# Sharing the first layer norm between VectorE and GpSimd in an eight-core mixer and feed-forward kernel

## The chip, the cores and the metric

The kernel runs on the 8 cores of one Trainium2 chip. Each core computes one of the 8 sequences of the batch (2048 tokens, 2048 features) on its own, with all weights, and no core talks to another. The metric is device time in microseconds (us) of the slowest core.

## The reference, cut to what matters

```python
x = x + _layernorm(attn(_layernorm(x)))     # attn: in/gate projections, conv, scan, out projection
x = x + _layernorm(ffn(_layernorm(x)))      # ffn: gate, up and down projections
...
def _layernorm(x, axis=-1, eps=1e-5):
    m = jnp.mean(x, axis=axis, keepdims=True)
    v = jnp.var(x, axis=axis, keepdims=True)
    return (x - m) / jnp.sqrt(v + eps)
...
proj = hidden_states @ in_proj_w.T          # 2048 -> 4096
gate = jax.nn.sigmoid(hidden_states @ gate_proj_w.T)
```

What is touched here is the first `_layernorm(x)`, whose result feeds `proj` and `gate`, and of it the first half of the tokens.

## The kernel before, in words

Features lie on partitions, tokens along the free axis. The 2048 features are 16 tiles of 128 (`NDC`, index d or k); the tokens are two halves of 1024 (`TH`), and the first half is taken as two quarters of 512 (`TS`). Each engine runs its own program, written out by hand in program order, and the engines meet at semaphores. There is no scheduler: what stands first in an engine's program goes first, and a wait holds everything behind it on that engine.

The part at issue is the start, `head()` in the programs of TensorE, ScalarE and VectorE. For quarter q:

- SyncE loads x into `xh` (f32, 128x512 a tile). Quarter 0 comes in eight transfers, quarter 1 in four, which SyncE issues after the first weight block `wB0` has landed.
- VectorE casts each tile to bf16 (`xbf`, two buffers), ScalarE squares it (`xsq`), and TensorE multiplies both by a matrix of 1/2048 (`head_stat`, L481 and L484), which leaves mean and mean square of every token on all partitions. `xbf` has two buffers, so VectorE and TensorE take turns.
- ScalarE and VectorE turn these into the inverse deviation `rh` and its product with the mean `mrh` (`inv_std`, `mean_rstd`).
- VectorE then normalizes the 16 tiles one after the other (`apply_head`, L1049): per tile a product `tmph = xh * rh` (L1052, f32 and bf16 in, bf16 out) and, after a wait for it, a difference `ln = tmph - mrh` (L1055, all bf16). Both operands of both lie in SBUF. Each raises the semaphore `v_ln0` by one.
- TensorE multiplies weight block 0 with tile k of the quarter as soon as `v_ln0` says that tile k is there (L501 and L513), for `proj` and for `gate` (`head_mm`, L489), two matmuls of 128x512 a tile. Tiles are taken in the order of k.

TensorE's order in the head is: statistics of quarter 0; block 0 with quarter 0; statistics of quarter 1; block 1 with quarter 0; block 0 with quarter 1, tile by tile; block 1 with quarter 1. After it comes stage B, in which two products of 32 matmuls each (`gemm`, L471) run for every one of 32 channel blocks, and the other engines do the convolution and the scan on what they leave.

GpSimd's program (`gpsimd_program`) issues the weight transfers through its own queue (L297). Before the transfer of block 2 it waits for the last transfer of quarter 1 (`x1_in[3]`); behind it, it loads `dtc` (L299), waits for that, and makes three small copies `dtx<-dtc` (L282, 128x128 bf16). Block 3's transfer waits for TensorE's first finished gate product (`t_gt`).

Of the kernel before, what the change touches and what calls it, by code (L numbers as in the profile page):

```python
# [9 lines left out]
BF16 = mybir.dt.bfloat16  # L10
# [8 lines left out]
NDC = D // 128  # L19
NCC = INNER // 128  # L20
NIC = FI // 128
TH = 1024
TS = 512
# [19 lines left out]

FIN_V = (9, 11, 13, 15)
FIN_S = (0, 1, 2, 3, 4, 5, 6, 7, 8, 10, 12, 14)


ITEM_B = (0, 48)
# [12 lines left out]
def build_nc():  # L61
# [18 lines left out]
    with st:  # L80
        def sem(nm):
            return S_(nc.semaphore(nm))
# [26 lines left out]
        s_mh = sem("s_mh")  # L109
        v_mh = sem("v_mh")  # L110
        v_ln0 = sem("v_ln0")

        s_sq = sem("s_sq")
        v_as = sem("v_as")
# [47 lines left out]
        RB = COMB + 65536  # L162
        RC = RB + 32768

        def at(nm, off, n, dt):
            return nc.alloc_sbuf_tensor_at(nm, [128, n], dt, offset=off)
# [22 lines left out]
        ln1 = at("ln1", RA, NDC * TH, BF16)  # L189
# [13 lines left out]
        xh = at("xh", COMB, 2 * NDC * TS, F32)  # L203
        xbf = at("xbf", RB, 2 * TS, BF16)
        xsq = at("xsq", RB + 2048, 2 * TS, BF16)
        rh = at("rh", RB + 4096, TH, BF16)
        mrh = at("mrh", RB + 6144, TH, BF16)
# [2 lines left out]
        xsq1 = at("xsq1", RC, NDC * TS, BF16)  # L210
        tmph = at("tmph", RB + 16384, 2 * TS, BF16)


        cbuf = at("cbuf", RC, 2 * TH, F32)
        Xb = at("Xb", RC + 8192, 4 * TH, BF16)
# [32 lines left out]
        def sub512(buf, j):  # L248
            return buf[:, j * TS:(j + 1) * TS]
# [21 lines left out]
        def n_win(n):  # L271

            return 16 * (n // 3 + 1)


        def gpsimd_program(g):
            def dt_weights(h, cc):

                i = NCC * h + cc
                if i >= 16:  # L280
                    g.wait_ge(t_dt, i - 15)
                g.tensor_copy(bass.AP(dtx, (cc % 16) * 128, [[16 * 128, 128], [64, 2], [1, 64]]),  # L282
                              bass.AP(dtc, 2 * cc, [[2 * NCC, 128], [1, 2], [0, 64]])
                              ).then_inc(g_dtx, 1)

            def stage_b(h):
                for cc in range(NCC):
                    n = ITEM_B[h] + cc
                    if n == 0:
                        g.wait_ge(x0_in[6], 16)  # L290
                    elif n == 2:
                        g.wait_ge(x1_in[3], 16)
                    if cc >= 3:
                        g.wait_ge(t_gt, NCC * h + cc - 2)
                    elif h == 1:
                        g.wait_ge(t_o, 14 + cc)
                    g.dma_start(wB[n % 3][:, :], wig_h[cc]).then_inc(w_in[n % 3], 16)  # L297
                    if n == 2:
                        g.dma_start(dtc[:, :], dtw_h).then_inc(dtw_in, 16)  # L299
                        g.wait_ge(dtw_in, 16)  # L300
                        dt_weights(0, 0)
                        dt_weights(0, 1)
                    if n >= 2:
                        dt_weights(h, cc)

            def stage_c(h):
                for d in range(NDC):
                    n = ITEM_C[h] + d
                    if d < 3:
                        g.wait_ge(t_gt, NCC * h + 30 + d)  # L310
                    else:
                        g.wait_ge(t_o, NDC * h + d - 2)
                    g.dma_start(wC[n % 3][:, :], wo_h[d]).then_inc(w_in[n % 3], 16)

            def stage_d(h):
                for i in range(NIC):
                    n = ITEM_D[h] + i
                    if i >= 3:
                        g.wait_ge(t_u, NIC * h + i - 2)
                    elif h == 0:  # L320
                        g.wait_ge(t_o, NDC + 14 + i)
                    else:
                        g.wait_ge(t_d, 14 + i)
                        g.wait_ge(wd8_out[(13 + i) % 3], 16 * ((13 + i) // 3 + 1))
                    g.dma_start(wD[n % 3][:, :], wgu_h[i]).then_inc(w_in[n % 3], 16)  # L325

            def stage_e0():
                for d in range(NDC):
                    n = ITEM_E[0] + d
                    if d < 3:  # L330
                        g.wait_ge(t_u, 46 + d)
                    else:
                        g.wait_ge(t_d, d - 2)
                        g.wait_ge(wd8_out[d % 3], 16 * (d // 3))
                    g.dma_start(wE[n % 3][:, :], wd_h[d]).then_inc(w_in[n % 3], 16)

            def identity():
                g.wait_ge(v_fin, 3 * NDC)
                g.memset(idone[:, :], 1.0).then_inc(g_id, 1)
                g.wait_ge(g_id, 1)  # L340
                g.affine_select(out=ident[:, :], in_=idone[:, :], pattern=[[-1, 128]],
                                compare_op=ALU.is_equal, fill=0.0, base=0,
                                channel_multiplier=1).then_inc(g_id, 1)

            def stage_e1():
                g.wait_ge(wd8_out[0], 16 * 6)
                g.wait_ge(wd8_out[1], 16 * 5)
                g.wait_ge(wd8_out[2], 16 * 5)
                for j in range(2 * NDC):
                    n = ITEM_E[1] + j  # L350
                    if j < 3:
                        g.wait_ge(t_u, NIC + 46 + j)
                    else:
                        g.wait_ge(t_d, NDC + j - 2)
                    g.dma_start(wE[n % 3][:, :], wd8_h[j % NDC]).then_inc(w_in[n % 3], 16)

            stage_b(0)
            stage_c(0)
            stage_b(1)
            stage_c(1)  # L360
            stage_d(0)
            stage_e0()
            stage_d(1)
            identity()
            stage_e1()


        def sync_program(y):
# [84 lines left out]
            for d in range(NDC):  # L453
                if d in FIN_V:
                    y.wait_ge(v_fin, 3 * 2 * NDC + FIN_V.index(d) + 1)
                else:
                    y.wait_ge(s_fin, FIN_S.index(d) + 1)
                y.dma_start(out_h[d * 128:(d + 1) * 128, TH + 768:2 * TH],
# [8 lines left out]
        def tensor_program(t):  # L467
# [9 lines left out]
            def head_stat(s, d, p_m, p_q):  # L477
# [7 lines left out]
                         sub512(xsq, d % 2) if s == 0 else sub512(xsq1, d),  # L485
                         start=(d == 0), stop=(d == NDC - 1)).then_inc(t_sth, 1)

            def head_mm(pair, w, k, off, sub):
                return t.matmul(P[pair][:, sub * TS:(sub + 1) * TS],  # L489
                                w[:, off + k * 128:off + (k + 1) * 128],  # L490
                                ln1[:, k * TH + sub * TS:k * TH + (sub + 1) * TS],
                                start=(k == 0), stop=(k == NDC - 1))

            def head():
                t.wait_ge(v_set, 3)
                for d in range(NDC):
                    head_stat(0, d, P[2], P[3])

                t.wait_ge(w_in[0], n_win(0))
                for k in range(NDC):  # L500
                    t.wait_ge(v_ln0, 2 * (k + 1))  # L501
                    head_mm(0, wB[0], k, 0, 0)
                    head_mm(2, wB[0], k, D, 0)

                for d in range(NDC):
                    head_stat(1, d, P[0], P[1])
                t.wait_ge(w_in[1], n_win(1))
                for k in range(NDC):
                    head_mm(1, wB[1], k, 0, 0)
                    head_mm(3, wB[1], k, D, 0)  # L510

                for k in range(NDC):
                    t.wait_ge(v_ln0, 2 * (NDC + k + 1))  # L513
                    a = head_mm(0, wB[0], k, 0, 1)
                    b = head_mm(2, wB[0], k, D, 1)
                a.then_inc(t_in, 1)
                b.then_inc(t_gt, 1)
                for k in range(NDC):
                    c = head_mm(1, wB[1], k, 0, 1)
                    e = head_mm(3, wB[1], k, D, 1)  # L520
                c.then_inc(t_in, 1)
                e.then_inc(t_gt, 1)
# [175 lines left out]
            def x2_mm(d):  # L698
                if d >= 6:
                    if d - 6 in FIN_V:  # L700
                        t.wait_ge(v_fin, 3 * 2 * NDC + FIN_V.index(d - 6) + 1)
                    else:
                        t.wait_ge(s_fin, FIN_S.index(d - 6) + 1)
                t.matmul(fin_bank(d), ident[:, :], of_pass(x2all, 1, d), start=True, stop=False)
# [74 lines left out]
        def scalar_program(s):  # L779
# [182 lines left out]
            def stage_e1():  # L962
                for j in range(2 * NDC):
# [18 lines left out]
                    if j == NDC:  # L982
# [5 lines left out]
                        of_pass(r_b, 1), s_m, v_m)  # L988
                for d in FIN_S:
                    s.wait_ge(t_fin, d + 1)  # L990
# [16 lines left out]
        def vector_program(v):  # L1007
# [39 lines left out]
                v.wait_ge(v_set, 7)  # L1047

            def apply_head(q):  # L1049
                for d in range(NDC):  # L1050
                    i = NDC * q + d
                    v.tensor_mul(sub512(tmph, d % 2), sub512(xh, i), sub512(rh, q)  # L1052
                                 ).then_inc(v_ln0, 1)
                    v.wait_ge(v_ln0, 2 * i + 1)
                    v.tensor_sub(ln1[:, d * TH + q * TS:d * TH + (q + 1) * TS],  # L1055
                                 sub512(tmph, d % 2), sub512(mrh, q)).then_inc(v_ln0, 1)

            def head():
                setup()
# [347 lines left out]
```

## Time and profile before

| | us |
|---|---|
| median of 3 runs | 3479.22 |
| lowest, highest | 3477.59, 3480.35 |
| the profiled execution | 3477.96 |
| its span, first to last instruction, slowest core | 3476.4 |
| spans of the other seven cores | 3464.5 to 3474.8 |
| TensorE busy | 3406.3 (98%) |
| VectorE busy | 1333.3 (38%) |
| ScalarE busy | 866.3 (25%) |
| GpSimd busy | 198.8 (6%) |

The span is that of one core in one execution; the time of the execution is 1.6 us longer. TensorE is busy for nearly all of it. The idle time that it has lies mostly in the first slice: in the page's row of 40 slices TensorE's first digit is 6, and nearly all others are 9. All rows below are of the slowest core.

### The profile page before, as it was taken

What the parts mean: (1) busy time and instruction counts of PE and PEld (TensorE: products, weight loads), DVE (VectorE), ACT (ScalarE), POOL (GpSimd) and SP (SyncE); (2) the same over time, 40 slices, a digit from 0 to 9 for tenths busy, and PEclk for the clock granted to TensorE, in tenths of its full rate; (3) what the DMA queues carried; (4) which work ended last, traced back from release to release, by engine and by line L of the source; (5) the groups of instructions that cost most, each with busy time, mean ns of one, the idle gap of its engine ahead of it and who ended that gap; (6) DMA issues with size and microseconds to landing.
All of it is one profiled execution on the core that took longest, in us unless ns stands there. A gap on an engine that the chain in (4) does not pass through costs nothing.

```text
span 3476.4 us, 40228 instructions; the slowest of 8 cores (3464.5 to 3476.4 us)
## 1 busy us (share of the span) xinstructions
PE 3406.3 (98%) x16428; PEld 1613.0 (46%) x16428; DVE 1333.3 (38%) x1390; ACT 866.3 (25%) x851; POOL 198.8 (6%) x311
## 2 busy tenths in 40 slices
PE   6999999999999997999999999999999999999999
PEld 2444444444444443444444444444444444446667
DVE  6777675537777755132343220111122200100115
ACT  3555552235555411022111100000110000001112
POOL 0111100001111000000000000000000000000000
PEclk9999999999999998999999999999999999999999
DMA  6444447634333475433565336544356743331116
GB/s 148 73 75 76 76 77 183 157 73 73 73 73 73 79 153 118 57 37 37 83 96 77 37 37 83 78 79 71 35 76 99 125 42 37 37 52 46 55 59 203
DMA packets 72006, 279.66 MB, mean 80 GB/s; under 512 B 8208, under 2 KB 10384, under 8 KB 59536
## 3 DMA queue, kind: packets, MB, share of 16 engines
q0 software_dynamic: 34704, 188.78, 38.6%
q1 hardware_dynamic: 37120, 88.32, 7.8%
q8 instruction: 132, 2.16, 0.2%
q14 instruction: 50, 0.41, 0.0%
HBM read 528.74 MB, written 37.75 MB: 163 GB/s over the span
## 4 chain that ended last, share of the span: by engine, by line
PE 94%; DVE 3%; DMA 2%; issue 1%; ACT 0%; SPq 0%; DVEq 0%; ACTq 0%
PE P L471 82%; PE P L740 9%; DMA xr<-x 2%; PE P L533 1%; DVE tmph L1052 1%; DVE ln L1055 0%; DMA xh<-x 0%; DVE attn L1182 0%; PE P L489 0%; DVE cbuf L1086 0%; DVE acc_q L1035 0%; PE P L589 0%; DVE acc_s L1031 0%; PE P L608 0%; PE P L606 0%
## 5 line engine op out<-in xcount | busy, mean ns | idle before, releaser
L471 PE MATMUL P<-ln,wB 128*128 128x512 bf16 x3968 | 866.9, 379 | 0.4 <-DVE mr_b L1013 0.4
L471 PE MATMUL P<-ln,wD 128*128 128x512 bf16 x3072 | 663.9, 379 | 0.0
L471 PE MATMUL P<-attn,wD 128*128 128x512 bf16 x3072 | 663.5, 379 | 0.0
L471 PEld LDWEIGHTS P<-ln,wB 128*128 128x128 bf16 x3968 | 388.2, 98 | 469.1 <-issue 1.5
L1204 DVE SCALAR_TENSOR_TENSOR fuse<-P,usc_s,gtmp 128x1024 bf16<-128x1024 f32 x96 | 123.2, 1284 | 1061.3 <-PE P L471 1061.3
L471 PEld LDWEIGHTS P<-ln,wD 128*128 128x128 fp8e4 x3072 | 300.6, 98 | 363.8 <-issue 2.3
L471 PEld LDWEIGHTS P<-attn,wD 128*128 128x128 fp8e4 x3072 | 300.6, 98 | 363.1 <-issue 1.1
L471 PE MATMUL P<-comb,wC 128*128 128x512 bf16 x2048 | 446.8, 381 | 7.6 <-ACT attn L897 7.6
L1086 DVE SCALAR_TENSOR_TENSOR cbuf<-P,chanv_s,cbuf 128x1023 f32<-128x1023 f32 (+2 forms) x192 | 246.1, 1282 | 235.5 <-ACT cbuf L849 221.7
L740 PE MATMUL P<-fuse,wE 128*128 128x256 bf16 (+1 forms) x2304 | 333.8, 308 | 0.0
L471 PE MATMUL P<-fuse,wE 128*128 128x512 bf16 x1536 | 331.7, 379 | 0.0
L929 ACT ACTIVATE gtmp<-P,gsc_s 128x1024 bf16<-128x1024 f32 x96 | 107.0, 1114 | 895.7 <-PE P L471 895.7
L471 PEld LDWEIGHTS P<-comb,wC 128*128 128x128 bf16 x2048 | 200.8, 98 | 253.3 <-issue 14.7
L740 PEld LDWEIGHTS P<-fuse,wE 128*128 128x128 fp8e4 x2304 | 225.4, 98 | 108.3
L471 PEld LDWEIGHTS P<-fuse,wE 128*128 128x128 fp8e4 x1536 | 150.3, 98 | 181.2
L804 ACT ACTIVATE sqb<-attn 128x1024 f32<-128x1024 bf16 x60 | 63.3, 1055 | 314.8 <-DVE attn L1182 241.6
L1035 DVE TENSOR_TENSOR acc_q<-acc_q,sqb 128x1024 f32<-128x1024 f32 x90 | 110.3, 1225 | 50.3 <-ACT sqb L804 50.3
L849 ACT ACTIVATE cbuf<-P,chanv_s 128x1024 f32<-128x1024 f32 x64 | 77.0, 1204 | 205.9 <-PE P L471 185.6
L325 POOL DMA_DIRECT2D wD<-wgu x96 | 50.7, 528 | 1306.4 <-PE P L471 1290.4
L1031 DVE TENSOR_TENSOR acc_s<-acc_s,ff 128x1024 f32<-128x1024 f32 x14 | 17.2, 1225 | 255.9 <-ACT ff L957 255.9
L857 ACT ACTIVATE Xb<-cbuf 128x1024 bf16<-128x1024 f32 x64 | 67.4, 1053 | 146.0 <-DVE cbuf L1094 73.8
L57 ACT ACT_TABLE_LOAD x79 | 101.4, 1283 | 2.5 <-PEq L62 1.1
(124 smaller groups left out, 1656.4 us busy)
## 6 DMA issues: line engine op xcount, KB each, us to landing
wB<-wig POOLq DMA_DIRECT2D x64, 1024.0 KB, 9.0
wD<-wgu POOLq DMA_DIRECT2D x96, 512.0 KB, 8.4
wE<-wd POOLq DMA_DIRECT2D x48, 768.0 KB, 5.6
wC<-wo POOLq DMA_DIRECT2D x32, 1024.0 KB, 10.9
xf<-x SPq DMA_DIRECT2D x32, 512.0 KB, 10.2
xr<-x SPq DMA_DIRECT2D x64, 256.0 KB, 6.4
wd<-wE SPq DMA_DIRECT2D x16, 768.0 KB, 3.5
x2scr<-attn SPq DMA_DIRECT2D x32, 256.0 KB, 6.8
```

The source lines that it names most:

```text
L57: return eng.add_instruction(mybir.InstLoadActFuncSet(name=nc.get_next_instruction_name(), act_func_set_id=idx, ins=[], outs=[]))
L325: g.dma_start(wD[n % 3][:, :], wgu_h[i]).then_inc(w_in[n % 3], 16)
L471: mm = t.matmul(ps[:, sub * TS:(sub + 1) * TS], w[:, w0 + k * 128:w0 + (k + 1) * 128], mov[:, k * TH + sub * TS:k * TH + (sub + 1) * TS], ...
L533: mm = t.matmul(P[3][:, sub * TS:(sub + 1) * TS], dtx[:, (cc % 16) * 128:(cc % 16 + 1) * 128], Xb[:, (cc % 4) * TH + sub * TS:(cc % 4) * T ...
L740: mm = t.matmul(bank[:, c:e], wE[n % 3][:, k * 128:(k + 1) * 128], fuse[:, k * TH + c0 + c:k * TH + c0 + e], start=(k == 0), stop=(k == NI ...
L804: s.activation(sqb[:, :], src, AF.Square).then_inc(s_sq, 1)
L849: s.activation(tok(cbuf, cc % 2), P[cc % 2][:, :], AF.Identity, bias=cv(5, cc), scale=cv(9, cc)).then_inc(s_tap, 1)
L857: s.activation(tok(Xb, cc % 4), tok(cbuf, cc % 2), AF.Silu).then_inc(s_X, 1)
L929: s.activation(tok(gtmp, i % 2), P[2 * i % 3][:, :], AF.Silu, scale=gsc[:, i:i + 1]).then_inc(s_si, 1)
L1035: v.tensor_add(acc_q[:, :], acc_q[:, :], sqb[:, :]).then_inc(v_aq, 1)
L1086: v.scalar_tensor_tensor(cbuf[:, c0 + sh:c0 + TH], pj[:, 0:TH - sh], cv(6 + k, cc), cbuf[:, c0 + sh:c0 + TH], ALU.mult, ALU.add).then_inc( ...
L1204: v.scalar_tensor_tensor(tok(fuse, i), P[(2 * i + 1) % 3][:, :], usc[:, i:i + 1], tok(gtmp, i % 2), ALU.mult, ALU.mult).then_inc(v_fu, 1)
```

## The change

GpSimd normalizes the tiles 2, 5, 8, 11 and 14 of both quarters (`LN_G`), VectorE the other eleven (`LN_V`). GpSimd has its own two intermediate buffers (`tmpg`) and its own semaphore (`g_ln0`); TensorE waits for tile k at the one or the other (`normalized`). The arithmetic is the same. GpSimd's five tiles of quarter 0 stand behind the transfer of weight block 1 and ahead of that of block 2; its five of quarter 1 stand behind the three small copies and ahead of the transfer of block 3.

```diff
+LN_G = (2, 5, 8, 11, 14)
+LN_V = (0, 1, 3, 4, 6, 7, 9, 10, 12, 13, 15)
...
+        tmpg = at("tmpg", RB + 18432, 2 * TS, BF16)
...
+            def apply_head(q):
+
+                g.wait_ge(v_mh, 2 * (q + 1))
+                for m, d in enumerate(LN_G):
+                    i = NDC * q + d
+                    n = len(LN_G) * q + m
+                    g.tensor_mul(sub512(tmpg, m % 2), sub512(xh, i), sub512(rh, q)
+                                 ).then_inc(g_ln0, 1)
+                    g.wait_ge(g_ln0, 2 * n + 1)
+                    g.tensor_sub(ln1[:, d * TH + q * TS:d * TH + (q + 1) * TS],
+                                 sub512(tmpg, m % 2), sub512(mrh, q)).then_inc(g_ln0, 1)
+
             def stage_b(h):
                 for cc in range(NCC):
                     n = ITEM_B[h] + cc
+                    if n == 2:
+                        apply_head(0)
+                    elif n == 3:
+                        apply_head(1)
...
+            def normalized(q, k):
+                if k in LN_G:
+                    t.wait_ge(g_ln0, 2 * (len(LN_G) * q + LN_G.index(k) + 1))
+                else:
+                    t.wait_ge(v_ln0, 2 * (len(LN_V) * q + LN_V.index(k) + 1))
...
                 for k in range(NDC):
-                    t.wait_ge(v_ln0, 2 * (k + 1))
+                    normalized(0, k)
                     head_mm(0, wB[0], k, 0, 0)
                     head_mm(2, wB[0], k, D, 0)
...
                 for k in range(NDC):
-                    t.wait_ge(v_ln0, 2 * (NDC + k + 1))
+                    normalized(1, k)
...
             def apply_head(q):
-                for d in range(NDC):
+                for m, d in enumerate(LN_V):
```

GpSimd's queue from its first weight transfer on, before. `wB` are the three weight buffers, `dtx` and `dtc` the small copies' output and input.

```order
L297 DMA wB_57<-wig 128x4096 [waits x0_in6]
L297 DMA wB_58<-wig 128x4096
L297 DMA wB_59<-wig 128x4096 [waits x1_in3]
L299 DMA dtc<-dtw 128x64
L282 COPY dtx<-dtc 128x128 [waits dtw_in]
L282 COPY dtx<-dtc 128x128 x2
L297 DMA wB_57<-wig 128x4096 [waits t_gt]
```

The same place after, from the transfer of block 1 to the first instruction of quarter 1 that GpSimd now has:

```order
L320 DMA wB_58<-wig 128x4096
L299 TENSOR_TENSOR tmpg<-xh,rh 128x512 [waits v_mh]
L302 TENSOR_TENSOR ln_70<-tmpg,mrh 128x512 [waits g_ln0]
...
L299 TENSOR_TENSOR tmpg<-xh,rh 128x512
L302 TENSOR_TENSOR ln_70<-tmpg,mrh 128x512 [waits g_ln0]
L320 DMA wB_59<-wig 128x4096 [waits x1_in3]
L322 DMA dtc<-dtw 128x64
L289 COPY dtx<-dtc 128x128 [waits dtw_in]
L289 COPY dtx<-dtc 128x128 x2
L299 TENSOR_TENSOR tmpg<-xh,rh 128x512 [waits v_mh]
```

Ten tensor operations of 128x512 (two a tile) now stand ahead of block 2's transfer, and ten more ahead of block 3's.

TensorE's queue where block 0 meets quarter 0, before:

```order
L489 MATMUL P<-ln_70,wB_57 128x512 [waits w_in0,v_ln0]
L489 MATMUL P<-ln_70,wB_57 128x512
L489 MATMUL P<-ln_70,wB_57 128x512 [waits v_ln0]
L489 MATMUL P<-ln_70,wB_57 128x512
L489 MATMUL P<-ln_70,wB_57 128x512 [waits v_ln0]
```

And after:

```order
L518 MATMUL P<-ln_70,wB_57 128x512 [waits w_in0,v_ln0]
L518 MATMUL P<-ln_70,wB_57 128x512
L518 MATMUL P<-ln_70,wB_57 128x512 [waits v_ln0]
L518 MATMUL P<-ln_70,wB_57 128x512
L518 MATMUL P<-ln_70,wB_57 128x512 [waits g_ln0]
```

TensorE's matmuls keep their order; the third tile's pair, and every third after it, now waits for GpSimd.

## Rows read from the trace of the kernel before

**Rows 1.** the page: its head, and the chain that ended last, by line

```profile
span 3476.4 us, 40228 instructions; the slowest of 8 cores (3464.5 to 3476.4 us)
...
PE P L471 82%; PE P L740 9%; DMA xr<-x 2%; PE P L533 1%; DVE tmph L1052 1%; DVE ln L1055 0%; DMA xh<-x 0%; DVE attn L1182 0%; PE P L489 0%; DVE cbuf L1086 0%; DVE acc_q L1035 0%; PE P L589 0%; DVE acc_s L1031 0%; PE P L608 0%; PE P L606 0%
```

**Rows 2.** timeline, VectorE, quarter 0: start us, us busy, line, operation, count [idle, releaser]

```profile
26.22 0.69 DVE L1052 TENSOR_TENSOR tmph<-xh,rh 128x512 bf16<-128x512 f32 x1
27.02 0.43 DVE L1055 TENSOR_TENSOR ln<-tmph,mrh 128x512 bf16<-128x512 bf16 x1
27.36 0.69 DVE L1052 TENSOR_TENSOR tmph<-xh,rh 128x512 bf16<-128x512 f32 x1
...
44.00 0.43 DVE L1055 TENSOR_TENSOR ln<-tmph,mrh 128x512 bf16<-128x512 bf16 x1
44.34 0.76 DVE L1071 CAST xbf<-xh 128x512 bf16<-128x512 f32 x2
45.71 0.43 DVE L1071 CAST xbf<-xh 128x512 bf16<-128x512 f32 x1 [0.60 <-PE P L484]
```

**Rows 3.** timeline, TensorE, quarter 0's products, then quarter 1's statistics, then products

```profile
30.10 4.87 PE L489 MATMUL P<-ln,wB 128*128 128x512 bf16 x14 [7.80 <-DMA wB<-wig]
35.51 0.59 PE L489 MATMUL P<-ln,wB 128*128 128x512 bf16 x2 [0.54 <-DVE ln L1055]
...
44.58 0.59 PE L489 MATMUL P<-ln,wB 128*128 128x512 bf16 x2 [0.54 <-DVE ln L1055]
...
54.70 0.38 PE L484 MATMUL P<-xsq,ones_bf 128*128 128x512 bf16 x1
54.91 8.54 PE L489 MATMUL P<-ln,wB 128*128 128x512 bf16 x38
...
77.64 7.50 PE L489 MATMUL P<-ln,wB 128*128 128x512 bf16 x34 [0.54 <-DVE ln L1055]
84.98 7.07 PE L471 MATMUL P<-ln,wB 128*128 128x512 bf16 x32
```

**Rows 4.** timeline, ScalarE, the last squares of quarter 1 and what follows them

```profile
49.45 2.19 ACT L822 ACTIVATE xsq<-xh 128x512 bf16<-128x512 f32 x4 [0.40 <-DMA xh<-x]
55.17 0.60 ACT L782 ACTIVATE vbh<-P 128x512 f32<-128x512 f32 x1 [3.53 <-PE P L484]
```

**Rows 5.** timeline, VectorE, quarter 1's normalizing

```profile
59.00 0.69 DVE L1052 TENSOR_TENSOR tmph<-xh,rh 128x512 bf16<-128x512 f32 x1
59.80 0.56 DVE L1055 TENSOR_TENSOR ln<-tmph,mrh 128x512 bf16<-128x512 bf16 x1
60.28 0.77 DVE L1052 TENSOR_TENSOR tmph<-xh,rh 128x512 bf16<-128x512 f32 x1
...
77.07 0.43 DVE L1055 TENSOR_TENSOR ln<-tmph,mrh 128x512 bf16<-128x512 bf16 x1
```

**Rows 6.** timeline, GpSimd, transfers and small copies

```profile
49.90 0.68 POOL L297 DMA_DIRECT2D wB<-wig  x1 [29.24 <-DMA xh<-x]
...
59.05 1.45 POOL L282 COPY dtx<-dtc 128x128 bf16<-128x128 bf16 x3 [7.94 <-DMA dtc<-dtw]
78.78 0.53 POOL L297 DMA_DIRECT2D wB<-wig  x1 [18.27 <-PE P L489]
...
101.23 0.30 POOL L282 COPY dtx<-dtc 128x128 bf16<-128x128 bf16 x1
...
115.47 1.53 POOL L282 COPY dtx<-dtc 128x128 bf16<-128x128 bf16 x1
```

**Rows 7.** timeline, VectorE, beside the last two of GpSimd's copies above

```profile
98.53 4.05 DVE L1086 SCALAR_TENSOR_TENSOR cbuf<-P,chanv_s,cbuf 128x1023 f32<-128x1023 f32 x3 [8.07 <-ACT cbuf L849]
...
114.62 2.29 DVE L1128 TENSOR_TENSOR_SCAN drv<-dkb,drv 128x1024 f32<-128x1024 f32 x1
```

**Rows 8.** one line's instructions, the small copies: duration ns min/median/max

```profile
L282 POOL COPY dtx<-dtc x64: 283/1217/2072, 59.1 to 1156.9; 128x128 bf16<-128x128 bf16 x64
```

More of the change, by code:

```diff
@@ L111, in build_nc @@
         v_ln0 = sem("v_ln0")
+        g_ln0 = sem("g_ln0")
         s_sq = sem("s_sq")
@@ L1049, in apply_head @@
             def apply_head(q):
-                for d in range(NDC):
+                for m, d in enumerate(LN_V):
                     i = NDC * q + d
-                    v.tensor_mul(sub512(tmph, d % 2), sub512(xh, i), sub512(rh, q)
+                    n = len(LN_V) * q + m
+                    v.tensor_mul(sub512(tmph, m % 2), sub512(xh, i), sub512(rh, q)
                                  ).then_inc(v_ln0, 1)
-                    v.wait_ge(v_ln0, 2 * i + 1)
+                    v.wait_ge(v_ln0, 2 * n + 1)
                     v.tensor_sub(ln1[:, d * TH + q * TS:d * TH + (q + 1) * TS],
-                                 sub512(tmph, d % 2), sub512(mrh, q)).then_inc(v_ln0, 1)
+                                 sub512(tmph, m % 2), sub512(mrh, q)).then_inc(v_ln0, 1)
             def head():
```

## The prediction

> **What bounds the kernel now.** I read the page first. The chain that ended last is TensorE's own matmuls for nearly all of the span, line 471 alone 82% of it, and VectorE's two lines of the first layer norm, 1052 and 1055, stand in it with about 1% between them [rows 1]. So the change touches one of the few places where TensorE is not what the end waits for, and whatever the head gains or loses is handed on to the end, as TensorE is dense behind it: from 77.64 us its matmuls follow each other without a wait into stage B, which starts at 84.98 [rows 3].
>
> Then the timelines of the head. In quarter 0 VectorE needs 1.14 us a tile: a product of 0.69 us starts at 26.22, the difference of 0.43 at 27.02 (0.11 after the product's end, since it waits for it), the next product at 27.36. Sixteen tiles last from 26.22 to 44.43 [rows 2]. TensorE catches up by 35 us, and then each tile's two matmuls wait 0.54 us for VectorE's line 1055, to the last at 44.58 [rows 3]. The statistics of quarter 1 follow, up to 54.70 + 0.38. They are paced by VectorE and TensorE handing each other two buffers: VectorE's casts wait for TensorE's line 484 [rows 2]; the last x arrived at 49.45, and its squares were ready by 51.64, so neither sets the end [rows 4]. From 54.91 TensorE has 32 matmuls that need nothing new and reaches quarter 1 at about 62; there it waits for VectorE again, whose sixteen tiles run from 59.00 to 77.50 [rows 5], until 77.64 [rows 3]. Both normalizing loops are therefore on the path, for their full length.
>
> **The change, part by part.** Taken from VectorE in each quarter: 5 tiles, 5 x 1.133 = 5.7 us (1.133 being the step from 26.22 to 44.34 divided by 16) [rows 2]. Eleven tiles are left, 12.5 us. If they ran as before, they would end at 26.22 + 12.5 = 38.7 in quarter 0.
>
> Added on GpSimd: 10 operations of 128x512 in each quarter, two operands in SBUF each. The trace has no such operation on GpSimd. Its nearest rows are the small copies, 128x128: 0.28 to 0.30 us where nothing is in their way [rows 6, 8]. By size that is 4 x 0.30 = 1.2 us for 512 elements and one operand. An upper bound is twice that, 2.4 us, for two operands; a lower one is VectorE's own 0.69 and 0.43, a mean of 0.56 [rows 2]. I take 1.2 us: it is from the same engine, and the fixed part of 0.30, which should not be multiplied by four, stands against the second operand.
>
> The page "GPSIMD Engine Reference" of the Trainium skill (section on elementwise operations side by side) gives 4497 ns for a two-operand addition of 2048 elements, so my estimate from it is 1.1 us for 512; no row here has such an operation. By it the sum below would be some 2 us smaller.
>
> Do the two engines run beside each other? That decides the case. Two kinds of rows speak to it. While VectorE runs a convolution step, one of whose operands is in PSUM (98.53 to 102.58), GpSimd's copy at 101.23 takes 0.30 us. While VectorE runs a scan with both operands in SBUF (114.62 to 116.91), GpSimd's copy that starts at 115.47 takes 1.53 and ends at 117.00, with the scan [rows 6, 7]; over all 64 copies the median is 1.2 us against a least of 0.28 [rows 8]. So GpSimd stands still under a VectorE operation with two operands in SBUF. In the other direction: at 59.05 three copies run during quarter 1's normalizing and take 1.45 us together, and just there VectorE's difference takes 0.56 instead of 0.43 and its next product 0.77 instead of 0.69 [rows 5, 6]. A small copy already holds VectorE up by 0.1 us. Both of VectorE's operations here are of the kind with two SBUF operands, and so are GpSimd's. I conclude that the two engines take turns.
>
> Then the loop lasts as long as the sum of both engines' work, whatever the order in which they take turns: 12.5 + 10 x 1.2 = 24.5 us, less what GpSimd does in VectorE's gaps of 0.11 us between a product and its difference, some 0.5 to 1.1, say 0.8: 23.7 us. Before it was 16 x 1.133 = 18.1 us. So quarter 0 ends 5.5 us later, near 50. TensorE's wait on tile 2, which now comes from GpSimd, holds up tile 3 and all behind it in its order, but costs nothing of its own: two matmuls of 0.59 us a tile [rows 3] are much less than the 1.5 us at which tiles come, and only the last tile counts. The statistics of quarter 1 are queued behind it on TensorE; x and its squares are there by then (51.64, while the statistics end near 60.5) [rows 4], and the pace of their exchange is as before. So the whole 5.5 us is passed on.
>
> GpSimd's queue: the ten operations of quarter 0 end by 50, about where it issues block 2's transfer today (49.90), so that transfer moves by at most 1 us; the weights are used from 84.98 on [rows 3, 6], cover of 25 us. Behind it the copies wait for their input until 59.05 and end at 60.5 [rows 6]. Quarter 1's mean and deviation come at 59.00 + 5.5 = 64.5, so GpSimd is free by then, with 4 us to spare; the copies no longer lie in VectorE's way, which gives back 0.2 us. Block 3's transfer waited until 78.78 for TensorE anyway [rows 6]. Quarter 1 costs 5.5 us by the same sum. The second loop moves the last tile from 77.5 to 88.5, and TensorE is dense from there.
>
> Sum: 2 x 5.5 = +11 us. On the profiled execution's own 3478.0 us that is 3489.0; the median of the runs is 1.3 us above that execution, which gives 3490.
>
> Bounds: with 2.4 us an operation each loop costs 24 - 0.8 - 5.7 = +17.5, together +35 (3514). With 0.56 us it is 5.6 - 0.8 - 5.7 = -0.9 each, together -2 (3477).
>
> **The rivals.**
> *The engines run side by side (3474.5).* Then a GpSimd tile takes 2 x 1.2 + 0.1 = 2.5 us beside VectorE, and quarter 0 ends at 26.2 + 12.5 = 38.7 on both. The gain there is cut by x: the last transfer comes at 49.45 [rows 4], and four casts and statistics follow at 0.63 each (sixteen take from 45.0 to 55.1 now) [rows 3], to 52.0 rather than 55.1, so 3.1 us. In quarter 1 VectorE would start at 56.0 and be done at 68.5, but GpSimd's tiles are queued behind the copies until 60.5, and its tile 14 comes at 60.5 + 12.5 = 73.0. TensorE is then 77.64 - 73.2 = 4.5 us earlier, which is all that reaches the end: 3479.2 - 4.5 = 3474.7, within 0.2%. For it: the scan itself runs 2.29 us over 1024 elements with a copy waiting beneath it, which is no sign of a stop [rows 7]. Against it: the held-up rows at 59.80 and 60.28 [rows 5]. Chance 0.15. With operations of 0.6 us beside that, it would be 68.7 in quarter 1 and -9 us, 3470; chance 0.04 of the 0.15.
>
> The page "SBUF — State Buffer" (on the shared port pair) says that VectorE operations with two SBUF operands and GpSimd operations that read SBUF hold the port by turns, the loser blocked for a whole instruction. By that rule this rival is excluded; the rows agree for GpSimd (1.53 us against 0.30) and show only 0.1 us of it for VectorE.
>
> *They take turns, but GpSimd is cheap (3483).* With 0.75 to 0.9 us an operation each loop costs 1 to 2.5 us, together 2 to 5 us: 3481 to 3484. Chance 0.14. This is what says "no change" although the mechanism is mine.
>
> *They take turns, and it is dearer (3506).* Two operands cost GpSimd twice, or every hand-over costs time of its own: 1.6 to 2.4 us an operation, +10 to +17.5 a loop, 3499 to 3514. Chance 0.13. TensorE's clock goes the same way: the first 14 matmuls at 30.10 took 4.87 us, 0.35 each, against 0.22 in the dense run at 54.91 [rows 3]; if it idles enough to lose its clock ahead of the two dense runs, 1 to 2 us more for each.
>
> *The change doesn't do what it says:* the order on the queues leaves no room for that; nothing is given to it.
>
> **How the numbers follow.** My forecast, 3486 to 3498, has 0.58; dearer turns 0.13; cheap turns 0.14; side by side 0.15. About 7 us, 0.2%, is what a measurement can tell from no change. Slower by more: 0.58 + 0.13, less a little at the forecast's lower edge, 0.69. Faster by more: 0.04. Within: 0.27. The range must leave out no more than 0.2: I cut off most of "side by side" below 3478 and the upper half of the dearer case: 3478 to 3504.
>
> **What would show it.** In the new profile, GpSimd's ten operations a quarter at 1.0 to 1.5 us each, with VectorE's products and differences lengthened from 0.69 and 0.43 by about as much whenever GpSimd's run; the last difference of quarter 0 at 49 to 51 and of quarter 1 at 87 to 90; stage B's first matmul at about 96 instead of 84.98; TensorE waiting for GpSimd at tile 2, 5, and so on or for VectorE at the last ones. If VectorE's operations stay at 0.69 and 0.43 and GpSimd's at their own length, the first rival holds. If VectorE's stay and GpSimd's are stretched, GpSimd is starved, with the same end. The forecast is wrong if GpSimd's operation is under 0.9 or over 1.6 us, or if anything in the head other than these loops proves to end last.

## Result, and the profile after

| | before | after |
|---|---|---|
| median of the runs | 3477.31 | 3484.65 |
| the profiled execution's span, slowest core | 3476.4 | 3480.0 |
| TensorE busy | 3406.3 | 3408.7 |
| VectorE busy | 1333.3 | 1338.9 |
| GpSimd busy | 198.8 | 226.7 |

The ratio of the times is 1.002, 95% interval 1.0013 to 1.0027: 4.5 to 9.4 us slower, about 7. Some runs of every kernel here are disturbed by a lower clock on one half of the chip: the ratios leave them out, the medians of this table are over all runs, and in e8 and e9 below only the four cores count that were undisturbed in the head (2, 3, 6 and 7; 4 to 7).

One core says little about a few us, so I read the head on all eight cores, from the timelines, and give medians in us. A loop runs from VectorE's first product to its last difference; "first `dt` product" is the start of TensorE's first matmul of `Xb` and `dtx` (line 533 before), the first fixed point after the head.

| | loop 0 | end of quarter 1's statistics | loop 1 | first `dt` product |
|---|---|---|---|---|
| before | 18.2 | 54.1 | 18.4 | 91.6 |
| after | 21.1 | 57.3 | 21.1 | 97.7 |

So the head is 6.1 us longer, which lies inside the 4.5 to 9.4 us of the whole. The page of the kernel after, head and chain by line, as [rows 1] (lines have moved: 1052, 1055, 489, 471 are now 1082, 1085, 518, 494):

```profile
span 3480.0 us, 40230 instructions; the slowest of 8 cores (3470.0 to 3480.0 us)
...
PE P L494 82%; PE P L769 10%; DMA xr<-x 2%; PE P L562 1%; DVE tmph L1082 1%; PE P L518 0%; DVE ln L1085 0%; DMA xh<-x 0%; DVE attn L1212 0%; DVE acc_q L1064 0%; DVE cbuf L1116 0%; DVE acc_s L1060 0%; PE P L618 0%; PE P L637 0%; PE P L635 0%
```

VectorE's two lines stand in the chain as before; GpSimd's don't. VectorE's timeline of quarter 0, which answers to [rows 2]:

```profile
24.70 0.69 DVE L1082 TENSOR_TENSOR tmph<-xh,rh 128x512 bf16<-128x512 f32 x1
25.49 1.19 DVE L1085 TENSOR_TENSOR ln<-tmph,mrh 128x512 bf16<-128x512 bf16 x1
26.60 1.64 DVE L1082 TENSOR_TENSOR tmph<-xh,rh 128x512 bf16<-128x512 f32 x1
28.34 1.19 DVE L1085 TENSOR_TENSOR ln<-tmph,mrh 128x512 bf16<-128x512 bf16 x1
...
38.01 1.64 DVE L1082 TENSOR_TENSOR tmph<-xh,rh 128x512 bf16<-128x512 f32 x1
39.75 0.43 DVE L1085 TENSOR_TENSOR ln<-tmph,mrh 128x512 bf16<-128x512 bf16 x1
40.09 0.69 DVE L1082 TENSOR_TENSOR tmph<-xh,rh 128x512 bf16<-128x512 f32 x1
...
45.41 0.43 DVE L1085 TENSOR_TENSOR ln<-tmph,mrh 128x512 bf16<-128x512 bf16 x1
```

And GpSimd's in the same stretch:

```profile
24.74 1.66 POOL L299 TENSOR_TENSOR tmpg<-xh,rh 128x512 bf16<-128x512 f32 x1 [5.58 <-DVE mrh L1042]
26.54 1.15 POOL L302 TENSOR_TENSOR ln<-tmpg,mrh 128x512 bf16<-128x512 bf16 x1
27.65 1.60 POOL L299 TENSOR_TENSOR tmpg<-xh,rh 128x512 bf16<-128x512 f32 x1
29.39 1.15 POOL L302 TENSOR_TENSOR ln<-tmpg,mrh 128x512 bf16<-128x512 bf16 x1
...
37.95 1.15 POOL L302 TENSOR_TENSOR ln<-tmpg,mrh 128x512 bf16<-128x512 bf16 x1
46.54 0.60 POOL L320 DMA_DIRECT2D wB<-wig  x1 [7.44 <-DMA xh<-x]
```

Read the two together. While GpSimd has work, to 39.1, VectorE's product takes 1.64 us instead of 0.69, its difference 1.19 instead of 0.43, in a fixed beat of 2.85 us: one tile of VectorE's and one of GpSimd's. From 39.75 on, with GpSimd done, they are at 0.43 and 0.69 again. GpSimd is held up too: its product takes 1.60 us where its difference takes 1.15. A tile on GpSimd thus adds 0.95 + 0.76 = 1.71 us to VectorE's loop and takes 1.13 from it. Five times the difference is 2.9 us, the lengthening of the loop from 18.2 to 21.1. GpSimd's operations are done long before VectorE's, so nobody waits for the last of them.

The rows also say how they share: one stands still while the other works. VectorE's product at 38.01 ends at 39.65. At its own 0.69 us it began to work at 38.96, 0.14 before GpSimd's last operation ended at 39.10; had it run at half speed beside that operation, it would have ended by about 39.2. GpSimd's product at 27.65 ends at 29.25, and 1.15 us before that (what e2 below shows it to take alone) is 28.10, again 0.14 before VectorE's product ended at 28.24. With four such hand-overs in a beat, the lengths alone give 0.69 + 0.43 + 1.15 + 1.15 - 4 x 0.14 = 2.86 us, and the beat is 2.85.

TensorE's timeline, to compare with [rows 3] (the last row is cut off by the window asked for; it is the start of stage B):

```profile
29.68 1.87 PE L518 MATMUL P<-ln,wB 128*128 128x512 bf16 x4 [1.84 <-DVE ln L1085]
32.53 1.01 PE L518 MATMUL P<-ln,wB 128*128 128x512 bf16 x2 [0.98 <-DVE ln L1085]
...
40.32 6.58 PE L518 MATMUL P<-ln,wB 128*128 128x512 bf16 x18 [1.08 <-DVE ln L1085]
...
89.36 5.99 PE L494 MATMUL P<-ln,wB 128*128 128x512 bf16 x27
```

Its waits are for VectorE's line, none for GpSimd's. Two matmuls now take 1.01 us where they took 0.59. The windows show why; TensorE's granted clock (PEclk, 1.00 is 2.4 GHz) over quarter 0's stretch of the kernel after:

```profile
core 7: us, PE busy (x) PEld busy (x) DVE busy (x) ACT busy (x) POOL busy (x), PEclk, DMA share, GB/s
24.70:46.50 21.80, 12.94 (x31) 3.52 (x32) 20.65 (x24) 6.99 (x13) 13.64 (x10) 0.53 0.94 245
```

TensorE is at its lower level, 1.2 GHz, for nearly the whole loop, after waits of 1.84 and 0.98 us between its short stretches of work. Quarter 1 has the same: from 70 to 75 us the clock is 0.50 on this core, and over 70 to 82 it is between 0.50 and 0.62 on all eight. It matters little, as tiles come slower than TensorE works: the statistics of quarter 1 begin 0.90 us after VectorE's last difference on this core, 0.81 and 1.08 on two others, and 0.57 to 0.59 on the other five, as on all eight before.

### The profile page after: what moved, and what is told of

Read it like the earlier page. It is cut to its first block, busy times and chain, and to the rows that moved or that the text cites. A ratio compares the mean times of both kernels' runs of the same rounds, so it can differ in the third digit from the quotient of the medians.

```text
span 3480.0 us, 40230 instructions; the slowest of 8 cores (3470.0 to 3480.0 us)
## 1 busy us (share of the span) xinstructions
PE 3408.7 (98%) x16428; PEld 1614.1 (46%) x16428; DVE 1338.9 (38%) x1370; ACT 866.9 (25%) x851; POOL 226.7 (7%) x331
## 4 chain that ended last, share of the span: by engine, by line
PE 94%; DVE 3%; DMA 2%; issue 0%; ACT 0%; SPq 0%; DVEq 0%; ACTq 0%
PE P L494 82%; PE P L769 10%; DMA xr<-x 2%; PE P L562 1%; DVE tmph L1082 1%; PE P L518 0%; DVE ln L1085 0%; DMA xh<-x 0%; DVE attn L1212 0%; DVE acc_q L1064 0%; DVE cbuf L1116 0%; DVE acc_s L1060 0%; PE P L618 0%; PE P L637 0%; PE P L635 0%
```

## The experiments

Theory: a VectorE operation with two operands in SBUF and a GpSimd operation cannot run at the same time; they take turns, and a tile that moves to GpSimd costs VectorE's loop the time for which GpSimd's two operations keep VectorE out. Rivals: something else in the changed code slows VectorE (its waits, the number of semaphores); they run side by side at reduced speed each, which the ends of the operations above already speak against; there is a fixed price for sharing at all.

| medians of eight cores, us | loop 0 | statistics end | loop 1 | first `dt` product |
|---|---|---|---|---|
| before | 18.2 | 54.1 | 18.4 | 91.6 |
| after | 21.1 | 57.3 | 21.1 | 97.7 |
| e1, GpSimd's work left out | 12.6 | 51.6 | 12.8 | 83.4 |
| e2, GpSimd after VectorE | 12.6 (VectorE's part) | 61.3 | 12.6 | 105.5 |
| e3, VectorE's operands in PSUM | 15.5 | 51.8 | 15.8 | 86.8 |
| e4, two tiles | 19.4 | 55.3 | 19.5 | 93.9 |
| e5, bf16 x, no GpSimd | 14.0 | 51.4 | 14.2 | 84.7 |
| e6, as e3 with six tiles | 14.1 | 52.1 | 14.1 | 88.7 |
| e7, only the product's operand in PSUM | 14.2 | 52.5 | 14.2 | 88.6 |
| e8, as e7, queue changed (four cores) | 14.2 | 51.7 | 14.2 | 85.1 |
| e9, quarter 0 alone (four cores) | 21.2 | 57.5 | 18.3 | 96.1 |

Four of them have one time each, 3467.6 us for e1, 3491.9 for e2, 3481.4 for e4 and 3478.2 for e7, beside a median of 3478.1 or 3478.2 for the kernel before; e9 has none that can be compared, only its head. The edits below are cut to the lines that matter.

**e1: leave GpSimd's work out.**

```diff
-                    g.tensor_mul(sub512(tmpg, m % 2), sub512(xh, i), sub512(rh, q)
...
-                    g.tensor_sub(ln1[:, d * TH + q * TS:d * TH + (q + 1) * TS],
...
+                for d in LN_G:
+                    g.memset(tok(ln1, d), 0.0).then_inc(g_ln0, 1)
...
-                    if n == 2:
+                    if n == 0:
                         apply_head(0)
```

> GpSimd's ten tile operations a quarter are left out (its five tiles are zeros, so this run computes less); VectorE still does only eleven tiles. Theory of turns at the shared port: VectorE's products and differences are back at 0.69 and 0.43 us, its loops last 12.5 us each instead of 21.1 in the changed kernel and 18.2 before, quarter 1's statistics end near 52 us because x bounds them, and the head ends 8 to 9 us earlier than in the kernel before. Rival, VectorE is slowed by something else in the changed code (its waits, TensorE's new waits): the loops stay near 21 us.

VectorE's two groups in the head of this run, with count, sum and mean in ns:

```profile
L1073 DVE TENSOR_TENSOR tmph<-xh,rh 128x512 bf16<-128x512 f32 x22 | 15.2, 690 | 0.2
L1076 DVE TENSOR_TENSOR ln<-tmph,mrh 128x512 bf16<-128x512 bf16 x22 | 9.4, 427 | 2.3
```

Unstretched, with the changed kernel's own waits and semaphores in place: it is GpSimd's operations that slow VectorE, and nothing else that was changed. The loop of 12.6 us is also what true concurrency would have given. The head ends 8.2 us earlier than before, and the statistics end at 51.6 although the loop ended at 37.9: x bounds them, and on the slowest core VectorE's casts waited 5.1 us for it.

**e2: GpSimd alone, after VectorE.**

```diff
-                g.wait_ge(v_mh, 2 * (q + 1))
+                g.wait_ge(v_ln0, 2 * len(LN_V) * (q + 1))
```

> GpSimd starts its five tiles only when VectorE's eleven of the quarter are done, so in quarter 1 nothing else touches the port. Theory of turns: a GpSimd operation alone holds the port for what it added to VectorE's in the changed kernel, 0.86 and 0.95 us plus start and end, so 1.0 to 1.1 us alone, VectorE's are 0.69 and 0.43 throughout, and each loop lasts 12.5 + 5 x 2.2 = 23.5 us, 2.4 more than in the changed kernel. Rival, both were only slowed by each other while truly side by side: GpSimd alone takes 0.6 to 0.8 us an operation and a loop lasts 19 to 20 us.

GpSimd's product and difference in this run (duration ns, min/median/max):

```profile
L299 POOL TENSOR_TENSOR tmpg<-xh,rh x10: 1147/1155/1342, 38.4 to 87.9; 128x512 bf16<-128x512 f32 x10
L302 POOL TENSOR_TENSOR ln<-tmpg,mrh x10: 1150/1152/1157, 39.7 to 89.2; 128x512 bf16<-128x512 bf16 x10
```

Alone, a GpSimd operation takes 1.15 us, f32 or bf16 alike, against the 1.0 to 1.1 that I had written; the one of 1.34 stood beside VectorE's casts of quarter 1. In the changed kernel it added 0.95 and 0.76 to VectorE's operations, 0.86 in the mean. So about 0.3 us of each, 0.14 at its start and at its end, lies beside VectorE's work; the rest excludes it. Putting them one behind the other cost 13.9 us in the head, of which the sum had 2 x (12.5 + 5 x 2.4 - 18.2) = 12.6. The 2.4 us a tile is two operations of 1.15 and the wait between them; I had written 2.2.

**e3: take the second SBUF operand away.** ScalarE writes the inverse deviation and its product with the mean to two idle PSUM banks as well, and VectorE reads them there. GpSimd keeps the SBUF copies.

```diff
+            def for_gpsimd(q):
+                s.activation(rp[q], sub512(vah, q), AF.Exp, scale=-0.5).then_inc(s_rg, 1)
+                s.wait_ge(v_mh, 2 * (q + 1))
+                s.activation(mrp[q], sub512(mrh, q), AF.Identity).then_inc(s_rg, 1)
...
-                    v.tensor_mul(sub512(tmph, m % 2), sub512(xh, i), sub512(rh, q)
+                    v.tensor_mul(sub512(tmph, m % 2), sub512(xh, i), rp[q]
...
-                                 sub512(tmph, m % 2), sub512(mrh, q)).then_inc(v_ln0, 1)
+                                 sub512(tmph, m % 2), mrp[q]).then_inc(v_ln0, 1)
```

> As the changed kernel, but VectorE reads the inverse deviation and its product with the mean from PSUM, into which ScalarE writes them beside the SBUF copies for GpSimd. VectorE's operations then have one SBUF operand. Theory that two SBUF operands on VectorE cause the turns: VectorE's operations are not stretched (product 0.69 us, difference 0.43 to 0.7), GpSimd's take 1.0 to 1.2, loops last 12.5 to 15.5 us, and the kernel is 6 to 9 us faster than the one before (3469 to 3472). Rival, any VectorE operation beside GpSimd's is held up: products at 1.6, loops at 21, 6 us slower than the kernel before.

VectorE's timeline while GpSimd works:

```profile
27.67 0.68 DVE L1095 TENSOR_TENSOR tmph<-xh,P 128x512 bf16<-128x512 f32 x1
28.46 0.69 DVE L1100 TENSOR_TENSOR ln<-tmph,P 128x512 bf16<-128x512 bf16 x1
```

GpSimd's beside it:

```profile
27.48 1.15 POOL L306 TENSOR_TENSOR ln<-tmpg,mrh 128x512 bf16<-128x512 bf16 x1
28.59 1.15 POOL L303 TENSOR_TENSOR tmpg<-xh,rh 128x512 bf16<-128x512 f32 x1
```

Neither engine is held up: 0.68 against 1.64 us, and GpSimd at its 1.15. So it is the second SBUF operand of VectorE's operations that makes the engines take turns. The operand's type changed with its place, from bf16 to f32, but type is not the reason: the scan under which a copy waited in the kernel before has f32 operands, both in SBUF [rows 7]. The price is that the difference runs at 0.69 instead of 0.43 with an operand in PSUM. The ratio to the kernel before is 0.9986 (0.9976 to 0.9997), 1 to 8 us faster; the head shows -4.8. I had expected 6 to 9 us: the loops came out at the upper edge of what I wrote and just above it, 15.5 and 15.8.

**e4: fewer tiles.**

```diff
-LN_G = (2, 5, 8, 11, 14)
+LN_G = (5, 11)
```

> GpSimd takes tiles 5 and 11 only, VectorE fourteen. Theory of turns: a tile that changes hands takes 1.13 us from VectorE and adds 1.71 us of GpSimd's port time, so each loop is 2 x 0.58 = 1.2 us longer than before (19.4 us) and the head ends 2.3 us later. Rival, a fixed price for switching engines and not one by tile: loops near 21 us as with five tiles. Rival, side by side: 14 x 1.13 = 15.9 us.

VectorE's timeline, just before and after GpSimd's last operation (29.36 to 30.51):

```profile
28.30 1.19 DVE L1085 TENSOR_TENSOR ln<-tmph,mrh 128x512 bf16<-128x512 bf16 x1
29.42 1.63 DVE L1082 TENSOR_TENSOR tmph<-xh,rh 128x512 bf16<-128x512 f32 x1
31.15 0.42 DVE L1085 TENSOR_TENSOR ln<-tmph,mrh 128x512 bf16<-128x512 bf16 x1
```

Loop 0 is 1.17 us longer for two tiles, 0.58 a tile; for five tiles it was 2.93, 0.59 a tile. The price goes by the tile, from the first one on, and the head is 2.3 us later, as written. There is no fixed price, and as two and five tiles lie on one line, no number of tiles should gain.

**e7: only the product.** As e3, but VectorE's difference reads both operands from SBUF again.

```diff
-                                 sub512(tmph, m % 2), mrp[q]).then_inc(v_ln0, 1)
+                                 sub512(tmph, m % 2), sub512(mrh, q)).then_inc(v_ln0, 1)
```

> As the changed kernel, but only VectorE's product reads its second operand from PSUM; its difference still has two SBUF operands. Theory that the turn is asked for by each VectorE operation with two SBUF operands: products stay at 0.69 us, differences are stretched from 0.43 to 0.6 to 1.3 while GpSimd works, loops last 15 to 18 us. Rival, that once GpSimd is busy all of VectorE is slowed, or that PSUM operands only helped because both were there: products at 1.6 again and loops near 21.

VectorE's timeline, and the end of it when GpSimd has finished:

```profile
26.87 0.67 DVE L1092 TENSOR_TENSOR tmph<-xh,P 128x512 bf16<-128x512 f32 x1
27.65 0.59 DVE L1095 TENSOR_TENSOR ln<-tmph,mrh 128x512 bf16<-128x512 bf16 x1
...
39.31 0.43 DVE L1095 TENSOR_TENSOR ln<-tmph,mrh 128x512 bf16<-128x512 bf16 x1
```

GpSimd's timeline in quarter 0 and in quarter 1:

```profile
27.92 1.34 POOL L302 TENSOR_TENSOR tmpg<-xh,rh 128x512 bf16<-128x512 f32 x1
29.40 1.15 POOL L305 TENSOR_TENSOR ln<-tmpg,mrh 128x512 bf16<-128x512 bf16 x1
...
60.12 1.03 POOL L292 COPY dtx<-dtc 128x128 bf16<-128x128 bf16 x3 [9.37 <-DMA dtc<-dtw]
61.12 1.15 POOL L302 TENSOR_TENSOR tmpg<-xh,rh 128x512 bf16<-128x512 f32 x1
...
72.59 1.15 POOL L305 TENSOR_TENSOR ln<-tmpg,mrh 128x512 bf16<-128x512 bf16 x1
```

The turn is asked for by each operation: the product is free, the difference waits, 0.59 instead of 0.43, and GpSimd's product waits 0.19 for VectorE's difference. The wait is at the low end of what I wrote, and the loop of 14.2 us below the 15 to 18, because the difference keeps falling near the end of a GpSimd operation. With 14.2 us this loop is shorter than e3's, since the difference keeps its faster rate. But the head does not follow: the first `dt` product comes at 88.6. The last rows show it. GpSimd starts quarter 1 at 61.12, behind the small copies, and ends at 73.7, when VectorE has long been done (70.5 by the median). The single time, 3478.2 us, doesn't show the 3.0 us that the head gained, and one time is too few to tell.

**e6: six tiles.** As e3, with `LN_G = (2, 5, 7, 10, 13, 15)`.

> As e3_psum_operands with six tiles on GpSimd and ten on VectorE. If the engines are free of each other there, VectorE needs 10 x 1.39 = 13.9 us and GpSimd 6 x 2.41 = 14.5, so each loop lasts 14.5 us instead of 15.45, and the head ends up to 1.9 us earlier than there; quarter 0's part is partly cut by x. If some turn-taking is left, GpSimd's operations are over 1.15 us and the loop is 15.5 or more.

The loops are 14.1 us, and GpSimd's operations stay at 1.15, so no turn-taking is left. In quarter 1 GpSimd again started late (60.99 on the slowest core) and ended at 75.5, and the head gains 2.9 us and not the 4.8 of e3, where GpSimd started quarter 1 late as well (59.85 on the slowest core) but with its five tiles was done at 71.93, before VectorE at 72.77. Its ratio is 0.9985 (0.9975 to 0.9995). I had expected it to be better than e3; it isn't in the head, for the queue's sake.

**e8: take the queue away.** As e7, with GpSimd's tiles of quarter 1 ahead of its wait for the copies' input.

```diff
                         g.dma_start(dtc[:, :], dtw_h).then_inc(dtw_in, 16)
+                        apply_head(1)
                         g.wait_ge(dtw_in, 16)
...
-                    elif n == 3:
-                        apply_head(1)
```

> As e7_psum_product_only, but GpSimd's five tiles of quarter 1 stand ahead of its wait for the small copies' input instead of behind the copies. In e7 GpSimd began quarter 1 at about 61 us, when VectorE was 4 us into its loop, and its last tile came 3 us after VectorE's. Theory that this queue is what held quarter 1 there: GpSimd begins with VectorE near 56 us, both are done by 70.5, and the first matmul of the dt product comes near 85 us instead of 88.6; the kernel is 6 to 8 us faster than the one before. Rival: the first matmul of the dt product stays near 88 us, because something else (the statistics, bounded by x, or the copies, now late at 69 us) holds it.

GpSimd's timeline in quarter 1:

```profile
57.05 1.15 POOL L302 TENSOR_TENSOR tmpg<-xh,rh 128x512 bf16<-128x512 f32 x1 [5.39 <-DVE mrh L1049]
...
68.72 1.15 POOL L305 TENSOR_TENSOR ln<-tmpg,mrh 128x512 bf16<-128x512 bf16 x1
69.82 0.95 POOL L292 COPY dtx<-dtc 128x128 bf16<-128x128 bf16 x3
```

It starts with VectorE and ends before it, the copies come ten us later at no cost, and the first `dt` product is at 85.1, 6.5 us earlier than before and 3.5 earlier than in e7. The ratio is 0.9967 (0.994 to 0.9994), 2 to 21 us faster, in which the 6 to 8 that I wrote lie. So sharing can be made to pay: with one VectorE operand out of SBUF, and with GpSimd's queue in order.

**e5: no second engine, a cheaper operation.** From the kernel before: all sixteen bf16 casts are kept, and the product reads them in place of the f32 x.

```diff
-        xbf = at("xbf", RB, 2 * TS, BF16)
+        xbf = at("xbf", RC + 16384, NDC * TS, BF16)
...
-                    v.tensor_mul(sub512(tmph, d % 2), sub512(xh, i), sub512(rh, q)
+                    v.tensor_mul(sub512(tmph, d % 2), sub512(xbf, d), sub512(rh, q)
```

> GpSimd takes no tile. VectorE keeps all sixteen bf16 casts of a quarter (16 buffers in place of two), so that the product reads bf16 and not f32, and casts no longer wait for TensorE's statistics. Theory (the head is worth what its loops last, and nothing is gained by a second engine): products 0.43 instead of 0.69 us, 0.88 a tile, loops of 14.0 us instead of 18.2; quarter 1's statistics bounded by x near 52 us; head 7 us earlier than in the kernel before, time 3470 to 3472. Rival: the product stays at 0.69 because it is bound by something else than f32 input, and only the freed casts gain 1 to 3 us.

VectorE's timeline of this run:

```profile
25.64 0.42 DVE L1054 TENSOR_TENSOR tmph<-xbf,rh 128x512 bf16<-128x512 bf16 x1
26.16 0.43 DVE L1057 TENSOR_TENSOR ln<-tmph,mrh 128x512 bf16<-128x512 bf16 x1
```

The product falls from 0.69 to 0.42 us, the loop from 18.2 to 14.0, the head by 6.9 us, as written. Of the head's gain 2.7 us show at the end of the statistics (54.1 to 51.4) and 4.2 in loop 1. The ratio is 0.9966 (0.9953 to 0.9979), 7 to 16 us faster than the kernel before; e8's ratio is the same within its interval, and both are clear of the changed kernel. The time was not as written: I expected 3470 to 3472 us, and the runs behind the ratio have a median of 3464.8. The head accounts for the lower edge of that; the profiled execution doesn't say where more would come from, and that stays open. It rounds x to bf16 once more ahead of the product.

**e9: quarter 0 alone.** The changed kernel's sharing, with VectorE doing all sixteen tiles of quarter 1.

```diff
-                for m, d in enumerate(LN_V):
+                for m, d in enumerate(LN_V if q == 0 else range(NDC)):
```

> The changed kernel's sharing in quarter 0 alone; VectorE does all of quarter 1. If the price of a loop is passed on in full through the statistics of quarter 1, the first dt product comes 2.9 to 3.2 us later than before, half of the changed kernel's 6.1. If the arrival of x gives cover behind quarter 0, it comes at the same time as before, and the changed kernel's loss is quarter 1's.

The statistics end at 57.5, near the 57.3 of the changed kernel: quarter 0's 2.9 us are passed on in full, and x gives no cover on this side. The first `dt` product is 4.5 us late, not the 2.9 to 3.2 that I wrote. Two of the four cores are at 3.1 and 3.9 late, two at 5.0 to 5.1. On one of the latter the granted clock of the dense stretch behind loop 1 reads:

```profile
core 5: us, PE busy (x) PEld busy (x) DVE busy (x) ACT busy (x) POOL busy (x), PEclk, DMA share, GB/s
79.70:96.70 17.00, 16.32 (x66) 6.85 (x66) 7.83 (x8) 7.83 (x8) 1.65 (x4) 0.88 0.60 103
```

TensorE entered its dense stretch at the lower level (0.50 from 80 to 83 us) and paid 1.8 to 1.9 us: from the end of loop 1 to the first `dt` product it is 17.0 and 17.1 us on these two and 15.2 on the two others. So the clock added up to 1.9 us on some cores and nothing on others of the same run, a size that the dearer rival had named; in the changed kernel itself it was 0.3 to 0.4 us on three of the eight cores. Why it fell on two cores and not on the other two stays open.

## Why the prediction was right, and where its sizes were off

- **The path.** Both loops end last in the head, and what they lose reaches the end. Right: 6.1 us in the head, about 7 in the time; e9 shows quarter 0's part passed on alone, up to the end of the statistics.
- **The engines take turns.** This was argued from the copy at 115.47 that waited under a scan and from a difference held up by 0.13 us [rows 5 to 7]. Right, and shown by e1, e3 and e7. The Trainium skill's page "SBUF — State Buffer" (who interferes with whom, on the shared port pair) has the loser blocked for the whole instruction; the trace agrees that it stands still and is not merely slowed, but a VectorE operation of 0.43 us took 1.19 beside a GpSimd one of 1.15, so 0.3 us of the latter's recorded time, 0.14 at either end, did not block. The rival "side by side" (3474.7) has fallen: VectorE's loop would have been the 12.6 us of e1, and it was 21.1.
- **The length of a GpSimd operation.** 1.2 us by size from the copies of 0.30 [rows 6, 8]; it is 1.15 alone (e2). The Trainium skill's page "GPSIMD Engine Reference" (elementwise, side by side) gave 1.1 by my estimate; the trace agrees. That the fixed part and the second operand would cancel was a guess, and no run shows either of them, so the good fit may be luck.
- **The step that was off: "12.5 + 10 x 1.2 = 24.5 us, less ... say 0.8".** I let all of an operation but 0.08 us hold VectorE up, from VectorE's gaps alone. What holds it up is 0.86 of 1.15; the rest overlaps not only with gaps but with VectorE's running. The loop is 12.5 + 8.6 = 21.1 us and not 23.7, so the price of the two loops is 5.7 us and not 11. The forecast of 3490 lies 5 us above the 3484.65 measured; 1.9 us of that is the level before (3479.2 from three runs, 3477.3 from all), the rest is this term. The measured time is inside the whole range and slower, as forecast, but below the 3486 to 3498 to which I had given 0.58: the range's wide lower side caught it, not the sum. The case which I named "cheap turns" (0.75 to 0.9 us an operation, 2 to 5 us, 3481 to 3484) is nearer to what happened; I had given it 0.14. Its price of 1 to 2.5 us a loop was too low as well, because it took off 0.8 us for the gaps a second time: 10 x 0.86 - 5.7 is 2.9.
- **What else was to be seen.** Loop ends at 49 to 51 and 87 to 90 were forecast; they are 46.4 and 82.4. Stage B's first matmul was forecast at about 96; it comes at 89.36 on the slowest core. GpSimd's operations were forecast at 1.0 to 1.5 us, with more than 1.6 as a sign against the forecast; its differences take 1.15 and its products 1.60, the first 1.66. That sign misfired: a product is long because it waits for its own turn. VectorE's operations were to be lengthened by about a GpSimd operation's length; it is 0.95 and 0.76. TensorE's waits are for VectorE only. GpSimd's queue was in time: block 2's transfer went out at 46.54 and quarter 1's tiles began with VectorE's.
- **The queue behind the copies** was costed at nothing for this change, with 4 us to spare. That was right. In the rival it cut the gain to 4.5 us where the loops alone would have given about 9 (quarter 1 done at 68.5 instead of 77.5). e6, e7 and e8 show that it does decide quarter 1 once the engines run side by side.
- **TensorE's clock** was named only in the dearer case. It fell through both loops, and cost 0.2 to 0.5 us in quarter 0 on three cores (0.81 to 1.08 against 0.58) and 0.3 to 0.4 behind quarter 1 on three.

## What to carry to other kernels

Ask of every elementwise operation that is to move from VectorE to GpSimd whether VectorE's remaining ones read two tensors from SBUF. If they do, the two engines take turns, and a tile gains only if the time for which GpSimd's operations on it keep VectorE out (here 1.71 us) is below its VectorE time (1.13). Moving one of VectorE's operands to PSUM frees both engines, at a price where VectorE's operation was a fast one (0.69 instead of 0.43 us), and making VectorE's own operation cheaper (bf16 in, 0.42 instead of 0.69 us) gained as much with no second engine.

## What the runs showed that I had not expected

- The turns settle into a strict beat: products 1.64, differences 1.19 us on all cores, period 2.85 us for one tile of each, and no engine starves.
- At every hand-over the two engines' recorded times overlap by 0.14 us, so about a quarter of a GpSimd operation (0.3 of 1.15 us) doesn't exclude VectorE.
- A VectorE difference with one operand in PSUM takes 0.69 us where the same from SBUF takes 0.43, so the cheapest mix was one operation of each kind (e7, e8).
- TensorE's granted clock fell to its lower level through loop 0 of the changed kernel (0.53 over the window) and again in the latter part of loop 1 (0.50 to 0.62 from 70 to 82 us), and in e9 stayed low into a dense stretch, for up to 1.9 us.
